# A graph network on one core: edge chunks of 128 rows, and one-hot blocks kept in DRAM between six convolutions

**Profiler page.** One profiled execution on the slowest core, in us unless ns is written; L12 is line 12 of the kernel. 1 busy time (PEld: TensorE's weight loads), 2 busy tenths in 40 slices (PEclk: granted clock), 3 DMA queues, 4 the chain that ended last, 5 costly groups with the idle time before them and its releaser, 6 DMA issues. The chain is left out here.

```text
span 8678.1 us, 154967 instructions
## 1 busy us (share of the span) xinstructions
PE 6115.5 (70%) x31268; PEld 4257.9 (49%) x31268; DVE 5702.4 (66%) x18840; ACT 3113.7 (36%) x8019; POOL 4334.8 (50%) x3897
## 2 busy tenths in 40 slices
PE   5759966487979866667766743499998932222998
PEld 1324412175867645545646533388887621112554
DVE  6967769587778776756567777544444334444898
ACT  0422204252523236635614324422322410000887
POOL 0754407746554442234354543245553047777899
PEclk9989959799999988889999965699999965555999
DMA  4023320086756466657655565566665952222554
GB/s 192 2 98 120 120 82 1 4 273 195 233 161 214 158 199 230 213 161 234 192 157 190 162 188 181 166 186 191 189 191 183 347 173 50 50 51 54 162 166 138
DMA packets 854330, 1357.49 MB, mean 156 GB/s; under 512 B 209272, under 2 KB 324070, under 8 KB 852958
## 3 DMA queue, kind: packets, MB, share of 16 engines
q1 hardware_dynamic: 487116, 929.10, 32.4%
q0 software_dynamic: 213888, 244.08, 11.6%
q10 hardware_dynamic: 152978, 180.04, 5.8%
HBM read 697.22 MB, written 655.64 MB: 156 GB/s over the span
## 5 line engine op out<-in xcount | busy, mean ns | idle before, releaser
L1281 POOL DMA_INDIRECT gcn_G<-T,by_dstother x600 | 762.9, 1271 | 1066.1 <-PE gcn_psS L1366 671.8
L1281 POOL DMA_INDIRECT sage_G<-T,by_dstother x600 | 760.2, 1267 | 915.4 <-PE sage_psS L1366 648.5
L1366 PE MATMUL gcn_psS<-gcn_G,gcn_OH 125*128 x3552 | 609.8, 325 | 437.7 <-DVE gcn_OH L1416 315.2
L1433 DVE SCALAR_TENSOR_TENSOR sage_AG<-sage_psS,WS_inv,sage_AG 128x128 f32 x1776 | 621.8, 350 | 366.2 <-DVE sage_AG L1433 170.1
L1433 DVE SCALAR_TENSOR_TENSOR gcn_AG<-gcn_psS,WS_dinv,gcn_AG 128x128 f32 x1776 | 622.5, 350 | 340.2 <-DVE gcn_AG L1433 171.8
L1366 PEld LDWEIGHTS gcn_psS<-gcn_G,gcn_OH 125*128 125x128 f32 x3552 | 524.5, 226 | 546.8 <-issue 545.2
L877 PE MATMUL e_psS<-e_msg,e_same 125*125 125x136 f32 x400 | 158.6, 500 | 739.7 <-issue 550.9
L1720 ACT ACTIVATE mlp_HT<-mlp_psH,m_b 128x512 f32<-128x512 f32 x392 | 269.5, 688 | 772.6 <-PE mlp_psH L1669 772.6
L1366 PEld LDWEIGHTS sage_psS<-sage_G,sage_OH 125*128 125x128 f32 x3552 | 466.7, 199 | 125.6 <-issue 108.5
L1366 PE MATMUL sage_psS<-sage_G,sage_OH 125*128 x3552 | 506.5, 287 | 20.0 <-POOLq L1274 12.4
L1644 POOL DMA_INDIRECT mlp_R<-PRE,ridx x392 | 422.7, 1078 | 192.5 <-issue 109.5
(11 more groups left out here) (365 smaller groups left out, 16639.1 us busy)
## 6 DMA issues: line engine op xcount, KB each, us to landing
sage_AG<-S SPq DMA_DIRECT2D x294, 256.0 KB
T<-sage_To SPq DMA_DIRECT2D x294, 256.0 KB
S<-sage_So SPq DMA_DIRECT2D x294, 256.0 KB
gcn_AG<-S SPq DMA_DIRECT2D x294, 256.0 KB
T<-gcn_To SPq DMA_DIRECT2D x196, 256.0 KB
S<-gcn_So SPq DMA_DIRECT2D x196, 256.0 KB
KV<-qkv_out ACTq DMA_DIRECT2D x98, 512.0 KB, 4.5
PRE<-pre_rows SPq DMA_DIRECT2D x50, 1000.0 KB
```

The costliest lines, as they stand in the source:

```text
L1281: pool.indirect_dma_start(out=G[:, c % RG * D:(c % RG + 1) * D], out_offset=None, in_=T_in[:, :], in_offset=bass.IndirectOffsetOnAxis(ap=b ...
L1366: last = nc.tensor.matmul(psS[s][:, m * P:(m + 1) * P], OH[:, s, m * P:(m + 1) * P], G[:, bass.ds(at[m], D)], start=True, stop=True)
L1433: nc.vector.scalar_tensor_tensor(here, psS[s][:, m * P:(m + 1) * P], WS[:, bass.ds(it.lin(SUB, m), 1)], here, ALU.mult, ALU.add)\
```

**Old kernel.**

| | before |
|---|---|
| device time, median of 3 | 8671.41 us (8670.75 to 8673.67) |
| the profiled execution | 8679.78 us, span 8678.1 us |
| PE busy | 6115.5 us (70%) |
| DVE busy | 5702.4 us (66%) |
| POOL busy | 4334.8 us (50%) |
| ACT busy | 3113.7 us (36%) |
| DMA, whole span | 1357.49 MB, mean 156 GB/s |
| granted PE clock, mean | 0.859 of full speed |

**Task.**

```python
def sage_conv(h, Wl, b, Wr):                       # block 1, three times
    agg = segment_sum(h[src], dst, N) * inv_deg    # gather by edge, sum by target node
    return agg @ Wl.T + b + h @ Wr.T

def _gcn_layer(x, W, b, src, dst, norm, n):        # block 2, three times
    h = x @ W
    msg = h[src] * norm[:, None]
    return segment_sum(msg, dst, n) + b
...
# block 3: sum, max and mean of edge_attr by source node, then an MLP of width 512
# block 4: attention over the edges of each target node, then an MLP of width 256
```

**Patch.** Chunks have 128 edges instead of 125 (196 chunks, 25,088 places; src and dst are first copied to padded arrays), so that the plan has 588 pairs and 147 steps. The first convolution makes the one-hot blocks as before, in a ring of four instead of two, and SP stores each (256 KB) to DRAM; the other five don't run `onehot`, and SP loads each block into the ring of four, at the head of its stages. In the sorts the one-hots are compared with a bf16 row of counts, centred at zero, instead of a float32 one. The loop ends of `edge_rows` and `attention` follow the new number of chunks.

```diff
-EC = 125
-NC = E // EC
+EC = 128
+NC = 196
+EP = NC * EC
...
-NT = 592
+NT = NC + NB * SUB
 SLOTS = NT // 4
...
-OPEN = 52
+OPEN = NC // SUB + 2
...
+                nc.vector.tensor_scalar(k["centred"][:, :], k["count"][:, :], float(-NCOL // 2), None, ALU.add)
...
# sort_edges, both passes
                     def onehots(c, u, q):
 
                         wait(dve, counted, c - 1)
-                        nc.vector.tensor_scalar(ohlo[:, u, :], k["count"][0:EC, 0:P], lo[:, bass.ds(c, 1)],
+                        nc.vector.tensor_scalar(ohlo[:, u, :], k["centred"][0:EC, 0:P], lo[:, bass.ds(c, 1)],
                                                 None, ALU.is_equal)
-                        nc.vector.tensor_scalar(ohhi[:, u, :], k["count"][0:EC, :], hi[:, bass.ds(c, 1)],
+                        nc.vector.tensor_scalar(ohhi[:, u, :], k["centred"][0:EC, :], hic[:, bass.ds(c, 1)],
                                                 None, ALU.is_equal).then_inc(oh, 1)
...
# conv_layer
-        OH = ph.sb("OH", [EC, 2, BLK])
+        OH = ph.sb("OH", [EC, 4, BLK])
...
+                def hot_rows(it):
+                    return k["OH"][bass.ds(it.lin(EC), EC), :]
+
+                def store_hot(it):
+                    it.wait(sp, hot, 1, 1)
+                    sp.dma_start(hot_rows(it), OH[:, it.mod(4), :]).then_inc(oh[it.mod(4)], 16)
+
+                def load_hot(it):
+                    it.wait(sp, done, 1, -3)
+                    sp.dma_start(OH[:, it.mod(4), :], hot_rows(it)).then_inc(oh[it.mod(4)], 16)
...
-                stages = [(0, NB, prefill)]
+                stages = [(2, SLOTS, store_hot)] if makes else [(0, SLOTS, load_hot)]
+                stages += [(0, NB, prefill)]
...
-                    it.wait(pe, hot, 1, 1)
+                    if makes:
+                        it.wait(pe, hot, 1, 1)
+                    else:
+                        it.wait_ring(pe, oh)
                     pe.wait_ge(arrived, need)
                     for m in range(SUB):
-                        last = nc.tensor.matmul(psS[s][:, m * P:(m + 1) * P], OH[:, s, m * P:(m + 1) * P],
+                        last = nc.tensor.matmul(psS[s][:, m * P:(m + 1) * P], OH[:, it.mod(4), m * P:(m + 1) * P],
                                                 G[:, bass.ds(at[m], D)], start=True, stop=True)
...
                 def onehot(it):
-                    s = it.mod(2)
-                    it.wait(dve, done, 1, -1)
+                    it.wait(dve, done, 1, -3)
+                    it.wait_ring(dve, oh, 4)
...
-                stages = [(2, SLOTS, add), (0, SLOTS, onehot)]
+                stages = [(2, SLOTS, add)]
+                if makes:
+                    stages += [(0, SLOTS, onehot)]
...
# load_weights
+                sp.wait_ge(filled, 1)
+                for x, name in enumerate(("src", "dst")):
+                    sp.dma_start(k[name][0:E].rearrange("(p m) -> p m", p=EW), ends[:, x, :]).then_inc(copied, 16)
+                    sp.dma_start(k[name][E:EP].rearrange("(a m) -> a m", a=1), more[:, :]).then_inc(copied, 16)
+                sp.wait_ge(copied, 64)
...
# gnn_kernel
         conv_layer(nc, k, "sage0", by_dst, "sage", T[0], S[0], inv, bias=k["s_b"][:, 0:1], w_next=s_w(1), two=True,
-                   T_out=T[1], S_out=S[1])
+                   T_out=T[1], S_out=S[1], makes=True)
```

More of the change, by code:

```diff
@@ L26 @@
 E = 25000
-EC = 125
-NC = E // EC
-assert NC * EC == E
+EC = 128
+NC = 196
+EP = NC * EC
+assert EP - EC < E <= EP and NC % 4 == 0
 NCOL = NB * SUB
@@ L191, in zero_rows @@
         eng.dma_start(rows[:, bass.ts(i, ZW)], k["zero"][:, :]).then_inc(k["zeroed"], 16)
-    eng.dma_start(k["PRE"][E:E + P, :], k["zero"][:, 0:HID]).then_inc(k["zeroed"], 16)
+    eng.dma_start(k["PRE"][EP:EP + P, :], k["zero"][:, 0:HID]).then_inc(k["zeroed"], 16)
 def sort_edges(nc, k, name, key, other, SRT, deg, keys_dram, keyrow, t):
@@ L202, in sort_edges @@
         lo = ph.sb("lo", [EC, NC])
-        hi = ph.sb("hi", [EC, NC])
+        hi, hic = ph.sb("hi", [EC, NC]), ph.sb("hic", [EC, NC])
         part = ph.sb("part", [EC, 3, NC], I32)
@@ L217, in sort_edges @@
             cols_ps = h.ps("cols_ps", [P, 512])
-            loaded, conv, turned, cols, oh, counted, chain, offed = (
-                h.sem(x) for x in ("loaded", "conv", "turned", "cols", "oh", "counted", "chain", "offed"))
+            loaded, conv, rows_in, turned, cols, oh, counted, chain, offed = (
+                h.sem(x) for x in ("loaded", "conv", "rows_in", "turned", "cols", "oh", "counted", "chain", "offed"))
             nload = 2 if other is not None else 1
@@ L226, in _ @@
                         sp.dma_start(raw[:, 1, :, :], rows(other)).then_inc(loaded, 16)
-                    sp.dma_start(keyrow[:, 1:1 + E],
-                                 key.rearrange("(a e) -> a e", a=1).broadcast_to([P, E])).then_inc(loaded, 16)
+                    sp.dma_start(keyrow[:, 1:1 + EP],
+                                 key.rearrange("(a e) -> a e", a=1).broadcast_to([P, EP])).then_inc(loaded, 16)
                     sp.wait_ge(loaded, 16 * (nload + 1))
@@ L239, in _ @@
                     if other is None:
-                        nc.gpsimd.iota(rec[:, :, 1], pattern=[[EC, NC]], base=0, channel_multiplier=1)
+                        nc.gpsimd.iota(part[:, 2, :], pattern=[[EC, NC]], base=0, channel_multiplier=1)\
+                          .then_inc(conv, 1)
                 @block.vector
                 def _(dve):
-                    ch = Chain(dve, chain, 8)
+                    ch = Chain(dve, chain, 9)
                     ch.start(0)
@@ L249, in _ @@
                         last = nc.vector.tensor_copy(rawf[:, x, :, :], raw[:, x, :, :])
-                    last.then_inc(conv, 1)
+                    last.then_inc(rows_in, 1)
                     dve.wait_ge(turned, 1)
@@ L254, in _ @@
                         nc.vector.tensor_copy(rec[:, :, 1], tp[0:EC, NC:2 * NC])
+                    else:
+                        dve.wait_ge(conv, 1)
+                        nc.vector.tensor_scalar(rec[:, :, 1], part[:, 2, :], float(E - 1), None, ALU.min)
                     nc.vector.tensor_copy(rec[:, :, 0], keycol[:, :])
@@ L264, in _ @@
                                                            ALU.mult, ALU.add))
+                    nc.vector.tensor_scalar(hic[:, :], hi[:, :], float(-NCOL // 2), None, ALU.add)
+                    ch.link(nc.vector.tensor_scalar(lo[:, :], lo[:, :], float(-NCOL // 2), None, ALU.add))
                     def onehots(c, u, q):
                         wait(dve, counted, c - 1)
-                        nc.vector.tensor_scalar(ohlo[:, u, :], k["count"][0:EC, 0:P], lo[:, bass.ds(c, 1)],
+                        nc.vector.tensor_scalar(ohlo[:, u, :], k["centred"][0:EC, 0:P], lo[:, bass.ds(c, 1)],
                                                 None, ALU.is_equal)
-                        nc.vector.tensor_scalar(ohhi[:, u, :], k["count"][0:EC, :], hi[:, bass.ds(c, 1)],
+                        nc.vector.tensor_scalar(ohhi[:, u, :], k["centred"][0:EC, :], hic[:, bass.ds(c, 1)],
                                                 None, ALU.is_equal).then_inc(oh, 1)
@@ L287, in _ @@
                 def _(pe):
-                    pe.wait_ge(conv, 1)
+                    pe.wait_ge(rows_in, 1)
                     for x in range(nload):
@@ L300, in _ @@
                     steps(pe, [(0, count)], NC, 2, 2, 2)
-                    pe.wait_ge(chain, 5)
+                    pe.wait_ge(chain, 6)
                     nc.tensor.matmul(cols_ps[:, 0:NCOL], k["one"][:, 0:P], deg[:, :], start=True, stop=True)
@@ L398, in _ @@
                     pool.dma_start(SRT[0:1, :], minus[0:1, :]).then_inc(edge, 16)
-                    pool.dma_start(SRT[E + 1:E + 2, :], minus[0:1, :]).then_inc(edge, 16)
+                    pool.dma_start(SRT[EP + 1:EP + 2, :], minus[0:1, :]).then_inc(edge, 16)
                     for c in range(NC):
@@ L426, in _ @@
                     sp.dma_start(srt[:, x, :, :, :],
-                                 SRT[shift:shift + E, :].rearrange("(a c p) w -> c a p w", a=2, p=EC))\
+                                 SRT[shift:shift + EP, :].rearrange("(a c p) w -> c a p w", a=2, p=EC))\
                       .then_inc(loaded, 16)
@@ L432, in _ @@
                 if other is None:
-                    sp.dma_start(keyrow[:, 1:1 + E],
-                                 keys_dram.rearrange("(a e) -> a e", a=1).broadcast_to([P, E]))\
+                    sp.dma_start(keyrow[:, 1:1 + EP],
+                                 keys_dram.rearrange("(a e) -> a e", a=1).broadcast_to([P, EP]))\
                       .then_inc(rowed, 16)
@@ L847, in finish @@
                         z[:, s, :].unsqueeze(2).broadcast_to([EC, H, DH]), ALU.mult).then_inc(out_ready, 1)
-                steps(dve, [(0, equal), (0, weigh), (1, messages), (2, finish)], NC, RE, RE, RE)
```

(61 more changed lines are left out.)

**Outcome.** The edit saved 3.8% of the run time.

| | before | after |
|---|---|---|
| device time, median of 4 | 8672.54 us | 8345.22 us (8337.45 to 8349.5) |
| ratio, 95% interval | | 0.962 (0.9604 to 0.9637) |
| span of the profiled execution | 8678.1 us | 8342.7 us |
| DVE busy | 5702.4 us | 5153.5 us |
| POOL busy | 4334.8 us | 3653.6 us |

The account below looks back on a forecast made before the run. DVE was taken to set the pace in most convolution time and to fill both sort passes. Convolutions 215 us, sorts 150, fewer chunks 30, less 5 for padding, make 390, less a little: 8300 us, range 8110 to 8470.

Parts of the forecast that it names:

- The term for the chunks: Gathers, `edge_rows` and attention: two per cent fewer chunks give some 30 us; padding costs 5 us.
- The convolutions were forecast at -215 us: Six convolutions: 65 us from opening steps in five layers plus the net of the fuller steps, 215 us saved in all.
- 505 us of one-hot work: Five convolutions: 0.68 us of DVE time taken from each of 148 steps, 505 us in all, not all coming back.
- each opening step: First 52 steps of five layers: 0.25 us saved in each, 65 us, with DMA and POOL at 2.1 us a step.
- the fuller steps: Other 98 steps: sage1 gives 35 us, sage2 50, gcn1 15, gcn2 80; gcn0 and sage0 lose 15 each.
- The sorts were forecast at -150 us: Both sorts: faster bf16 one-hot compares on DVE in counting and ranking passes save 150 us in all.
- one element per ns: Sorts: the 392-column one-hots took 418 ns, read as about one element per ns on DVE.
- half with bf16: Sorts: with a bf16 operand the one-hot compares were taken at half their time.
- Counting: Counting pass of the sorts: gains some 50 us in each sort.
- the second ranking: Ranking pass of the second sort: gains perhaps 40 us; the first gains little, as POOL's scatters nearly fill its 308 us.
- The way to the other side: Added loads delay stores and gathers, some 490 fuller steps grow 0.6 us or more, bf16 no faster: near 8720 us; slower 0.04.

**Why the prediction was right in the total and wrong in how it came about.**

The main cause of the 327 us is the length of a chunk, 128 rows instead of 125. With everything else of the change in place and the one-hot blocks moved as 128 rows, chunks of 125 took 8591.4 us, and chunks of 128 took 8345.2: 246 us, of which about 155 lie in the attention, 60 in the convolutions, 21 in `edge_rows` and 17 in the sorts. The rest of the change brought 76 us on top of the kernel before (8667.9 us beside it): 47 us where the sorts' compares read bf16 (the start of `plan` in the kernels with chunks of 125: 1730.2 to 1683.5 us) and 38 us in the convolutions by shared blocks (3584.0 to 3546.1 us); other stages vary by some us.

**The term for the chunks failed.** The prediction gave "two per cent fewer chunks" 30 us in gathers, `edge_rows` and attention, where 180 us came in the last two alone (159 and 21; of the 159, 155 by the length of the chunks with all else equal). It counted chunks and didn't ask what one costs. An indirect DMA of 125 rows held POOL for 1.20 to 1.24 us, one of 128 rows for 0.95 to 1.03, one of 112 rows for 0.95 to 0.98. The attention has three for each chunk, and POOL, which issues them, waited for other engines for only 7 us in it, so it fell from 999.3 to 840.4 us. With 125 of the 128 rows moved, and all else left alone, it went back to 968.7 us; with 112 rows it took 832.5. What could have been read beforehand: POOL was busy for 735 of the 980 us of that stretch, and most of the rest was its issue, so any change in an indirect DMA's price would show in full. The price of 128 rows stood in the same trace: the MLP block gathers `PRE` by 128 rows of 2 KB, and POOL's median there was 0.96 us, against 1.23 us for the attention's gather of 125 rows of 1 KB (min/median/max in ns):

```profile
L1644 POOL DMA_INDIRECT mlp_R<-PRE,ridx x392: 945/959/1508, 5579.3 to 6643.4; - x196
L774 POOL DMA_INDIRECT e_G<-KV,by_dstother x200: 1207/1233/1336, 7030.5 to 8002.0; - x100
```

Why POOL takes longer for 125 rows stays open. It is not a matter of how many engines report the landing: an indirect DMA of the attention made 16 semaphore updates with 125, 128 and 112 rows alike (3,136 for 196). Its queue had 96 packets for each DMA with 125 rows (57,600 for 600) and 37 with 128 (21,952 for 588).

**The convolutions were forecast at -215 us and gave -98.** Of these, 69 come from sharing and 29 from the chunks (the changed kernel with every convolution making its own blocks took 3555.4 us there, the kernel before 3584.0).
- The prediction said that DVE would give back only part of the 505 us of one-hot work taken from it. That was right; the size was too high. Blocks that cost neither DVE work nor loads (four of them used over and over) shortened five layers by 159 us. In an opening step (one of the first 52, in which no finished block leaves yet) the one-hot of 0.68 us lay between the adds of two steps, where DVE is idle for 0.43 us without it, and from add to add only 0.10 us went. The forecast took 0.25 us for each opening step by bounds of DMA and POOL; what holds it is DVE's own row of adds and gaps, and over five layers the openings gave 57 us for 65, part of it by one step fewer in each (51 for 52). With no loads at all sage1's opening was only 1 us shorter than with them, so DMA was not its limit.
- The miss lies in the fuller steps, forecast at -150 us and, from first turned block to last, measured at -52 in six layers: sage1 -9 for a forecast of -35, gcn1 +4 for -15, gcn2 -46 for -80, sage2 -38 for -50, gcn0 +8 and sage0 +30 for +15 each. Where DMA engines reach a share of 0.94 (sage1, gcn0) the added 256 KB a step is paid for: with the loads left out gcn0 takes 18 us less, gcn1 21, sage1 7. The forecast had this mechanism, and the sign in sage0 and gcn0, but took it too low in sage0, sage1 and gcn1. In gcn2 the DMA engines are busy for 0.74 of a stretch and DVE for 36 of 50 us. There PE waited for the one-hot before (in 5250 to 5500 us of the span) and waits for DVE's add now (in 5150 to 5350 us), and no experiment took that apart (us in total, times, longest):

```profile
PE gcn_psS L1366 <- DVE gcn_OH L1416: 154.3, 47, 4.0
```
```profile
PE gcn_psS L1392 <- DVE gcn_AG L1459: 115.9, 41, 3.4
```

**The sorts were forecast at -150 us and gave -65.** The step "one element per ns", and hence "half with bf16", failed. With float32 the 128-column compare of the counting pass took 286 ns and the 392-column one 418: 132 ns for 264 columns, so by a line through these two widths 0.5 ns a column on top of 222 ns that don't depend on the width. With bf16 they took 254 and 316: 0.23 ns a column and 224 ns fixed. The rate did double; the fixed part is most of what is left. The Trainium skill, "VectorE: DVE Perf Modes", section "The perf-mode tier table", puts a `tensor_scalar` at 2x for float32 and 4x for bf16 in SBUF, and these two slopes agree with it. Counting was forecast at some -50 us in each sort and gave -15 (141.1 to 125.7 us in the first), and the second ranking -14 for -40; in the ranking passes DVE's other lines (619 and 345 ns a chunk) are unchanged. Nor are the 65 us all due to the compares: with bf16 compares and chunks of 125 the sorts gave 48, and the first ranking stayed at 357 us (359 before), as its scatters of 125 rows still took POOL 1.19 us each. Chunks of 128 brought these to 0.96 us and that ranking to 339.

**The way to the other side that the prediction named** was contention: added loads that delay the stores and gathers in the same queues. With 128-row blocks it did not decide the sign. It would have with 125-row ones: the same sharing, with 250 KB blocks of 125 rows, took 9278.2 us, 611 us slower than the kernel before, at a DMA share of 0.59 in an opening; blocks padded to 128 rows brought it to 8591.4 us. So sharing pays only with blocks of 128 rows: 38 us in the convolutions with chunks of 125, 69 with chunks of 128. The Trainium skill, "DMA: Bandwidth & Descriptors", section "Why a DMA increments its semaphore by 16 and not by 1", says that a DMA is split over the largest number of engines up to 16 that divides the outermost dimension of both its sides. By that rule a block of 125 rows runs on five engines and one of 128 on all 16. The trace agrees: a block's DMA of 125 rows made six updates of its semaphore, to which it adds 16 in all (5,328 updates for 888 DMAs), which fits five engines and one update for the rest, and one of 128 rows made 16.

So errors of opposite sign nearly cancelled, which is luck: 202 us too much for convolutions and sorts together (117 and 85), and about 150 us too little for attention and `edge_rows`. The range held the time for that reason, not because its terms were right.

**What to carry to other kernels.**

Before anything else, look at the row counts of DMAs: where they are no multiple of 16, try one, padding with zeros if need be, for indirect DMAs (0.96 us for 1.23 here, by 128 rows for 125) and for plain ones whose landing is waited for (9278 us became 8591 by padding alone). And read such a price from the profile: the cheaper gather already stood in the trace of the kernel before. Before an instruction is taken off a busy engine, look on the timeline at what its neighbours leave: if it fills a gap that the next wait would open anyway, only the rest is won. A block that is recomputed in 0.68 us and reloaded with 256 KB is close to an even trade where DMA engines are already busy for some 0.75 of the time (against the same kernel with every convolution making its blocks, sage1 gained 15 us and gcn0 lost 12).

**What the runs showed of the hardware that was not expected.**

- An indirect DMA's time on POOL falls from 125 rows (1.20 to 1.24 us in the attention) to 128 (0.96 to 1.03) and is about the same at 112 (0.95 to 0.98), and the packets are equal for 112 and 128 rows (109,888 in the whole kernel) and more for 125 (143,360 with the attention's alone at 125).
- A plain DMA of 125 rows of 2 KB slows a stream of steps to 3.6 us at a DMA share of 0.59, where one of 128 rows does 2.4 us at 0.82 to 0.90. The one updates its semaphore six times, the other 16 times; an indirect DMA makes 16 updates with either count of rows.
- A DVE compare into bf16 has some 220 ns that don't depend on width (by a line through 128 and 392 columns), with float32 and with bf16 operands alike.
